# Weight-only products ahead of and between the first layers' stages, and feed-forward norms in blocks of four tiles

**Trace summary.** One profiled execution on the slowest core, in us unless ns is written; L12 is line 12 of the kernel. 1 busy time (PEld: TensorE's weight loads), 2 busy tenths in 40 slices (PEclk: granted clock), 3 DMA queues, 4 the chain that ended last, 5 costly groups with the idle time before them and its releaser, 6 DMA issues.

```text
span 2674.8 us, 34886 instructions
## 1 busy us (share of the span) xinstructions
PE 2203.2 (82%) x10182; PEld 1298.6 (49%) x10182; DVE 2150.8 (80%) x9008; ACT 1575.8 (59%) x2342; POOL 553.5 (21%) x427
## 2 busy tenths in 40 slices
PE   6599656777778758888899889999994899988997
PEld 3466333434444434455555545555552555545665
DVE  1512599999999989999898898998898989987445
ACT  1122134556666637777777777887773878785222
POOL 0000002222223213222223313322311233231000
PEclk9599667789889979999999999999997999988999
DMA  2000000000000000000000000000000000002000
GB/s 67 1 0 0 16 1 1 1 1 1 1 1 1 1 0 1 1 1 1 1 1 1 1 1 1 1 1 1 1 1 0 1 1 1 1 3 70 1 1 16
DMA packets 18072, 13.65 MB, mean 5 GB/s; under 512 B 6975, under 2 KB 15817, under 8 KB 17865
## 3 DMA queue, kind: packets, MB, share of 16 engines
q1 hardware_dynamic: 13824, 8.92, 1.3%
q10 hardware_dynamic: 4038, 2.37, 0.3%
HBM read 9.19 MB, written 2.10 MB: 4 GB/s over the span
## 4 chain that ended last, share of the span: by engine, by line
PE 46%; DVE 36%; ACT 10%; issue 4%; POOL 2%; DVEq 2%; ACTq 1%; POOLq 0%
PE bank L935 10%; DVE cand L1238 9%; PE bank L919 7%; PE bank L903 7%; DVE F L1309 5%; ACT R L630 5%; PE bank L1007 5%; PE bank L920 3%; DVE W L1268 2%; PE bank L1015 2%; ACT R L580 2%; DVE W L1267 2%; DVE R L1296 2%; DVE r L1298 2%; DVE r L1293 2%
## 5 line engine op out<-in xcount | busy, mean ns | idle before, releaser
L903 PE MATMUL bank<-hT,qT 128*128 128x512 f32 (+3 forms) x1280 | 599.6, 606 | 211.3 <-ACT R L580 118.7
L1238 DVE MAX8 cand<-R 128x8 f32<-128x12 f32 (+15 forms) x4096 | 673.9, 224 | 3.8 <-ACT R L580 3.7
L935 PE MATMUL bank<-WP,Y 128*128 128x512 f32 x1088 | 582.2, 628 | 0.5 <-ACT WP L637 0.2
L447 POOL TENSOR_TENSOR X<-R,X 128x144 f32<-128x144 f32 (+15 forms) x64 | 163.9, 2561 | 1843.0 <-ACT X L623 1843.0
L903 PEld LDWEIGHTS bank<-hT,qT 128*128 128x128 f32 x1280 | 246.9, 212 | 482.7 <-issue 202.6
L919 PE MATMUL bank<-ident,R 128*128 128x128 f32 x2176 | 436.1, 283 | 23.6 <-ACT R L630 15.9
L630 ACT ACTIVATE R<-R,negm 128x144 f32<-128x144 f32 (+15 forms) x256 | 309.6, 1211 | 183.3 <-DVEq L1393 183.3
L920 PE MATMUL bank<-nidentb,F 128*128 128x128 bf16 x2176 | 404.4, 222 | 0.0
L637 ACT ACTIVATE WP<-bank 128x512 f32<-128x512 f32 x544 | 321.3, 594 | 119.7 <-PE bank L920 109.1
L919 PEld LDWEIGHTS bank<-ident,R 128*128 128x128 f32 x2176 | 311.6, 143 | 153.4 <-issue 92.1
L580 ACT ACTIVATE R<-bank 128x1024 f32<-128x1024 f32 (+7 forms) x384 | 290.8, 772 | 141.9 <-PE bank L903 73.8
(11 more groups left out here) (244 smaller groups left out, 2753.4 us busy)
## 6 DMA issues: line engine op xcount, KB each, us to landing
R<-in_L_attn_Wkv ACTq DMA_DIRECT2D x2, 512.0 KB, 8.7
out<-X SPq DMA_DIRECT2D x1, 1024.0 KB, 5.1
R<-in_L_ffn_gate_w SPq DMA_DIRECT2D x1, 1024.0 KB, 8.0
R<-in_L_ffn_up_w SPq DMA_DIRECT2D x1, 1024.0 KB, 11.5
out<-X SPq DMA_DIRECT2D x4, 256.0 KB, 2.3
R<-in_L_attn_Wq ACTq DMA_DIRECT2D x1, 512.0 KB, 6.6
WP<-in_L_attn_Wo ACTq DMA_DIRECT2D x1, 512.0 KB, 10.7
R<-in_L_ffn_wi SPq DMA_DIRECT2D x1, 256.0 KB
```

What stands on the lines that cost most here:

```text
L447: pool.tensor_tensor(OV[i - 2][:, 0:n], S[:, k % NS, i, 0:n], OV[i - 2][:, 0:n], ALU.subtract)\
L903: last = pe.matmul(to, qT[:, k % 2, i, :], hT[:, a:b], start=True, stop=b < n, skip_group_check=True)
L935: pe.matmul(bank[6], Y[:, j, :], PT[:, (blocks_before(k) + j) % 4, :], start=(j == 0), stop=(j == k // 4))\
L1238: mark(dve.max(cand[:, :, c, i], lists(S[:, k % NS, i, 0:n], n, c)))
```

**Starting point.**

| what | value |
|---|---|
| time before, median of 3 runs | 2672.58 us (2666.22 to 2674.03) |
| the profiled execution's own time | 2676.88 us |
| its span in the trace | 2674.8 us |
| TensorE matmuls busy | 2203.2 us (82%) |
| VectorE busy | 2150.8 us (80%) |
| ScalarE busy | 1575.8 us (59%) |
| GpSimd busy | 553.5 us (21%) |
| mean granted TensorE clock | 0.904 of full speed |

**Computes.**

```python
x = x + _layernorm(_L0_attn_ref(_layernorm(x), W_qkv, b_qkv, ...))
x = x + _layernorm(_L0_ffn_ref(_layernorm(x), wi, bi, wo, bo, lora_A, lora_B, gate_w, gate_b))
x = x + _layernorm(_L1_attn_ref(_layernorm(x), Wq, Wkv, Wo, bo, pre_proj, post_proj, mem_k, mem_v))
x = x + _layernorm(_L1_ffn_ref(_layernorm(x), ...))

# first attention
qkv = x @ W_qkv + b_qkv
pq, pk = phi(q), phi(k)                     # elu + 1
kv = einsum('bshd,bshm->bhmd', pk, v)
attn = einsum('bshd,bhmd,bsh->bshm', pq, kv, z)

# second attention: q, k and v are x times weights, with 16 memory rows in front
dots = einsum('bhid,bhjd->bhij', q, k) * SCALE
dots = einsum('bhij,hk->bkij', dots, pre_proj)
# causal mask, top 64 of a row, softmax, product with v
out = out.transpose(0, 2, 1, 3).reshape(b, n, H * DH)
return out @ Wo + bo
```

**Patch.** The transposes of all weights come first on TensorE, ahead of h0. Memory scores and the first two G products stand between the queries' product and the sum of keys and values; the other two G products, M and MV stand behind the linear attention's products, ahead of h1. GpSimd scales the keys' weights in 32 pieces through a ring of eight buffers. VectorE scales the memory keys, prepares the values' weights and evicts the products for keys and values, adding their bias from a copy that a DMA spread over the partitions, so that the matmul of a row of ones with the bias is left out. The norms behind the feed-forward are taken for four tiles at a time, right behind their block, and the turned rows of a block are made behind the next block's output.

```diff
+        kvb = SA[:, 12672:12928]
-        mkS = SA[:, 2048:4096].rearrange("p (c k m) -> p c k m", c=8, k=H1)
+        mkS = BIG[:, 10256:12304].rearrange("p (c k m) -> p c k m", c=8, k=H1)
-        WkS = BIG[:, 4096:4096 + 8192].rearrange("p (r c k n) -> p r c k n", r=2, c=8, k=4)
+        WkS = BIG[:, 6160:6160 + 4096].rearrange("p (r k n) -> p r k n", r=8, k=4)
...
+            pool.wait_ge(s_pre, 1)
+            pool.wait_ge(s_drain_a, fills.drained(fills.index(("wqkv", 3))))
+            for n in range(32):
+                g, c = divmod(n, 8)
+                if g:
+
+                    if c == 7:
+                        pool.wait_ge(s_fill, fills.index(("G", g - 1)) + 1)
+                    else:
+                        pool.wait_ge(s_G, 7 * (g - 1) + c + 1)
+                pool.tensor_tensor(WkS[:, c], WkT[:, c, :].unsqueeze(1).to_broadcast([P, 4, P]),
+                                   pre_b[:, c, 4 * g:4 * g + 4].unsqueeze(2).to_broadcast([P, 4, P]), ALU.mult)\
+                    .then_inc(s_WkS, 1)
...
-            act.dma_start(rows[:, 0:256], bqkv[P:3 * P].rearrange("(a n) -> a n", a=1)).then_inc(s_w0, 16)
+            act.dma_start(kvb, bqkv[P:3 * P].rearrange("(a n) -> a n", a=1).to_broadcast([P, 2 * P])).then_inc(s_w0, 16)
...
+            drain_G(0)
+            drain_G(1)
+            drain_G(2)
+            sqrt(2)
+            drain_G(3)
+            for g in range(4):
+                drain(("M", g), M[:, 4 * g:4 * g + 4, :].rearrange("p h n -> p (h n)"))
             sqrt(3)
+            for g in range(4):
+                drain(("MV", g), MV[half(g), g // 2, :], src=lambda k: k[0:GU * MEM, :])
...
+                        drain_h2(b - 2)
+                    if b and n == 2:
+                        sqrt(2 + 2 * b, 4 * b - 4, 4 * b)
+                    if b and n == 5:
+                        sqrt(3 + 2 * b, 4 * b - 4, 4 * b)
...
+            drain_h2(2)
+            sqrt(10, 12, NT)
+            sqrt(11, 12, NT)
+            drain_h2(3)
...
+            def turn_block(which, b):
+                k = open_fill((which[0], which[1], b))
+                for i in range(4):
+                    last = pe.transpose(k[:, P * i:P * i + P], Y[:, 4 * b + i, :], ident[:, :])
+                last.then_inc(s_fill, 1)
...
-                    pe.matmul(k[:, 256 * i:256 * i + 256], hT[:, P * t:P * t + P], Wqkv_sb[:, P:3 * P], start=True, stop=False)
-                    last = pe.matmul(k[:, 256 * i:256 * i + 256], onerow[:, :], rows[:, 0:256], start=False, stop=True)
-                last.then_inc(s_fill, 1)
...
+            pe.wait_ge(s_wa, 16 * 9)
+            for b in range(6):
+                k = open_fill(("wqkv", b))
+                for i in range(4):
+                    c = 4 * (b % 2) + i
+                    last = pe.transpose(k[:, P * i:P * i + P], (Wq_r, Wk_r, Wv_r)[b // 2][:, P * c:P * c + P], ident[:, :])
+                last.then_inc(s_fill, 1)
+            k = open_fill("memk")
+            for c in range(8):
+                last = pe.transpose(k[:, MEM * c:MEM * c + MEM], mk_r[:, P * c:P * c + P], ident[0:MEM, 0:MEM])
+            last.then_inc(s_fill, 1)
+            k = open_fill("memv")
+            for c in range(8):
+                last = pe.transpose(k[:, MEM * c:MEM * c + MEM], mv_r[:, P * c:P * c + P], ident[0:MEM, 0:MEM])
+            last.then_inc(s_fill, 1)
+
+            pe.wait_ge(s_rows, 1)
+            for b in range(4):
+                turn_block(("h", 0), b)
+            pe.wait_ge(s_w0, 16 * 6)
+            pe.wait_ge(s_drain_a, fills.drained(fills.index(("h", 0, 3))))
+            for b in range(8):
+                k = open_fill(("kv", b))
+                for i in range(2):
+                    t = 2 * b + i
+                    last = pe.matmul(k[:, 256 * i:256 * i + 256], hT[:, P * t:P * t + P], Wqkv_sb[:, P:3 * P], start=True, stop=True)
+                last.then_inc(s_fill, 1)
+            for b in range(4):
+                k = open_fill(("q", b))
+                pe.matmul(k, Wqkv_sb[:, 0:P], hT[:, 512 * b:512 * b + 512], start=True, stop=True).then_inc(s_fill, 1)
+
+            k = open_fill("memscore")
+            pe.wait_ge(s_mkS, 1)
+            for c in range(8):
+                last = pe.matmul(k[:, 0:H1 * MEM], WqT[:, c, :], mkS[:, c].rearrange("p k m -> p (k m)"),
+                                 start=(c == 0), stop=(c == 7))
+            last.then_inc(s_fill, 1)
+
+            def gram(g):
+                k = open_fill(("G", g))
+                for c in range(8):
+                    pe.wait_ge(s_WkS, 8 * g + c + 1)
+                    pe.matmul(k, WqT[:, c, :], WkS[:, c].rearrange("p k n -> p (k n)"),
+                              start=(c == 0), stop=(c == 7)).then_inc(s_fill if c == 7 else s_G, 1)
+
+            gram(0)
+            gram(1)
+            pe.wait_ge(s_pk, 1)
+            k = open_fill("kvsum")
+            for t in range(NT):
+                last = pe.matmul(k[:, 0:P + 1], kvr[:, t, 0:P], kvr[:, t, P:257], start=(t == 0), stop=(t == NT - 1))
+            last.then_inc(s_fill, 1)
+            pe.wait_ge(s_pq, 1)
+            pe.wait_ge(s_kvm, 1)
+            for b in range(8):
+                k = open_fill(("att", b))
+                for i in range(2):
+                    t = 2 * b + i
+                    last = pe.matmul(k[:, 256 * i:256 * i + 144], pqT[:, P * t:P * t + P], kvm, start=True, stop=True)
+                last.then_inc(s_fill, 1)
+
+            gram(2)
+            gram(3)
+            pe.wait_ge(s_wv, 1)
+            for g in range(4):
+                k = open_fill(("M", g))
+                pe.matmul(k, hot[:, 0, :], hot[:, :, :].rearrange("p i c -> p (i c)"), start=True, stop=False,
+                          skip_group_check=True)
+                for i in range(4):
+                    c, e = divmod(4 * g + i, 2)
+                    last = pe.matmul(k[:, P * i:P * i + P], WvZ[:, c, e, :], Wo_sb[:, c, :], start=False, stop=True,
+                                     skip_group_check=True)
+                last.then_inc(s_fill, 1)
+            for g in range(4):
+                k = open_fill(("MV", g))
+                for i in range(4):
+                    c, e = divmod(4 * g + i, 2)
+                    last = pe.matmul(k[0:GU * MEM, P * i:P * i + P], mvZ[:, c, e, :], Wo_sb[:, c, :], start=True, stop=True, skip_group_check=True)
+                last.then_inc(s_fill, 1)
+
+            pe.wait_ge(s_rows, 2)
+            for b in range(4):
+                turn_block(("h", 1), b)
...
+                if b:
+                    pe.wait_ge(s_rows, 2 + b)
+                    turn_block(("h", 2), b - 1)
+            pe.wait_ge(s_rows, 6)
+            turn_block(("h", 2), 3)
...
+            dve.wait_ge(s_wa, 16 * 9)
+            link(dve.tensor_scalar(pre_b, pre_b, DH ** -0.5 * LOW, None, ALU.mult))
+            dve.sem_inc(s_pre, 1)
+            dve.wait_ge(s_drain_a, fills.drained(fills.index("memk")))
+            dve.tensor_tensor(mkS, mkT.unsqueeze(2).to_broadcast([P, 8, H1, MEM]), bc(pre_b, MEM), ALU.mult)\
+                .then_inc(s_mkS, 1)
+            dve.wait_ge(s_drain_a, fills.drained(fills.index("memv")))
+            mark(dve.tensor_copy(sm[:, 4, 0:8], WvT[:, :, P - 1]))
+            mark(dve.tensor_copy(sm[:, 5, 0:8], Wo_sb[:, :, P - 1]))
+            mark(dve.tensor_copy(sm[:, 6, 0:1], bob[:, P - 1:P]))
+            mark(dve.memset(WvZ, 0.0))
+            link(dve.memset(mvZ, 0.0))
+            for e in range(2):
+                own = slice(DH * e, DH * e + DH)
+                mark(dve.tensor_tensor(WvZ[own, :, e, :], WvT[own], bc(sm[own, 4, 0:8], P), ALU.subtract))
+                for j in range(2):
+                    m0 = MEM * (2 * j + e)
+                    mark(dve.tensor_copy(mvZ[own, j::2, e, m0:m0 + MEM], mvT[own, j::2, :]))
+            mark(dve.tensor_tensor(Wo_sb, Wo_sb, bc(sm[:, 5, 0:8], P), ALU.subtract))
+            link(dve.tensor_scalar(bob[:, :], bob[:, :], sm[:, 6, 0:1], None, ALU.subtract))
+            dve.sem_inc(s_wv, 1)
+
+            dve.wait_ge(s_w0, 16 * 6)
+            for b in range(8):
+                k = drained(("kv", b)).rearrange("p (t c) -> p t c", t=2)
+                dve.tensor_tensor(kvr[:, 2 * b:2 * b + 2, 0:256], k, kvb.unsqueeze(1).to_broadcast([P, 2, 2 * P]), ALU.add)\
+                    .then_inc(s_drain_v, 1)
...
-            dve.wait_ge(s_dve, done[0])
-            dve.wait_ge(s_drain_v, fills.drained(fills.index(("ffn0", 3))))
-            dve.wait_ge(s_drain_a, fills.drained(fills.index("memk")))
-            dve.tensor_tensor(mkS, mkT.unsqueeze(2).to_broadcast([P, 8, H1, MEM]), bc(pre_b, MEM), ALU.mult)\
-                .then_inc(s_mkS, 1)
-            for g in range(4):
-                if g >= 2:
-                    dve.wait_ge(s_fill, fills.index(("G", g - 2)) + 1)
-                for c in range(8):
-                    ins = dve.tensor_tensor(WkS[:, g % 2, c], WkT[:, c, :].unsqueeze(1).to_broadcast([P, 4, P]),
```

(158 more changed lines are left out.)

**Forecast.** In front of the loop one engine was taken to work at a time. Terms: -74 (one block's tail) + 2 (transposes between blocks) - 4 (earlier h1) - 1 (clock) = -77 us, so 2596 us, range 2580 to 2616 us.

**Outcome.** Run time went down by 2.8%.

The changed kernel took 2591.61 us (median of 4 runs, 2588.66 to 2596.91) against 2673.31 us for the kernel before (4 runs): ratio 0.9717, 95% interval 0.9688 to 0.9746, which is 81.7 us less. The profiled execution took 2588.66 us, with a span of 2586.9 us where it was 2674.8 us: 87.9 us less.

The account below looks back on a forecast made before the run.

Parts of the forecast that it names:

- bias matmuls: Keys and values ahead of h1: leaving out sixteen bias matmuls of about 1.2 us takes away 19 us.
- the sum ahead of h1: All changes ahead of h1 together: h1 expected at 108 instead of 112 us, 4 us less.
- The tail of one block: Between feed-forward and loop: 87.5 us become one block's tail, estimated at 13 us, which saves 74 us.
- the transposes between the blocks: In the feed-forward: three transposes of h2 among the blocks give back 2 us.
- The weight transposes: In front, ahead of h0: turning the weights first delays h0 by about 4 us.
- The wait ahead of the keys' sum: Memory scores and two G products, 7 us each, put about 14 us more than the old wait there.
- TensorE's idle stretch ahead of h1: The other two G products, M and MV fit TensorE's idle 24.80 us there if the clock stays up.
- by the clock: Behind the start of h1: filling the idle stretch could save up to 10 us, of which 1 was counted.
- The prediction's way to a slower kernel: GpSimd four times as long beside VectorE, about 34 us a G product, ending near 2695 us; slower 0.02.

**Why the prediction was right.**

The prediction was 2596 us, 77 us less than before; 2591.61 us and 81.7 us less were measured. The main cause is the one it named: work left the stretch between the feed-forward's last output and the loop, which shrank from 87.5 to 10.8 us, 76.8 us of the 85.9 us by which the loop starts earlier. That the moved work does not delay h1 rests on a second cause, the bias matmuls of keys and values, which the prediction sized too small: with them put back, h1 started at 124.36 us, later than the 112.06 us of the kernel before. That the sum ahead of h1 came out near the forecast was in part luck, a balance of errors told below.

- The tail of one block. The prediction was that only one block's norms would stand in that stretch, 74 us saved, with 2 us given back by the transposes between the blocks. Measured: 76.8 us saved; each interleaved transpose takes 0.5 us of TensorE, 1.0 us for the two that stand between blocks. The norms in blocks alone are worth 16.5 us of loop start: with the norms taken over all tiles again the kernel took 2604.56 us, and TensorE waited 22.76 us for them instead of 7.74 us.

- The bias matmuls, forecast at 19 us, are the mis-sized term. The forecast took sixteen matmuls of 1.2 us away and left the other sixteen at the speed of before. In the kernel before, from h0 over the keys and values (L746) and the queries (L751) to the keys' sum (L755):

```profile
20.49 3.65 PE L734 MATMUL bank<-ident,Y 128*128 128x128 f32 x16 [20.49 <-DVEq L1097]
24.92 1.19 PE L746 MATMUL bank<-WP,hT 128*128 128x256 f32 x2 [0.78 <-ACT hT L483]
...
61.68 6.06 PE L751 MATMUL bank<-hT,WP 128*128 128x512 f32 x8
73.99 6.77 PE L755 MATMUL bank<-R 128*128 128x129 f32 x32 [6.25 <-DVE R L1108]
```

In the changed kernel all products for keys and values take 7.1 us where they took 36.8 us (from 24.92 to 61.68 us), 29.6 us less, because the remaining matmuls take 0.45 instead of 1.15 us each. With the bias matmuls put back the kernel took 2609.08 us: 32 matmuls needed 33.2 us, the clock fell from full to 0.50 within the stretch though TensorE was never idle in it, and the loop started 18.7 us later. Of the step from 1.15 to 0.45 us, 1.15 to 0.63 us is the clock in that run; the rest came with the one-row matmuls at the full clock too. The Trainium skill (TensorE: Matmul & The Clock Gate, "What's actually happening") says that the clock goes by how busy the engine has been. By the trace's busy time this run differs: busy for 12.00 of 12.00 us, the engine was granted 0.50, and the measurement decides.

- The weight transposes, forecast to delay h0 by 4 us, delayed it by 8.7 us (20.49 to 29.23 us). TensorE, which now starts with the feed-forward's weights, waits for a DMA until 21.30 us and then turns weights for 8 us. About 1.6 us of the delay is another cost that was not forecast, the copy of the bias on every partition, a load of 128 KB instead of 1 KB issued by ScalarE. In the three kernels with it ScalarE is done issuing loads at 15.83 to 16.24 us and the normalized rows are ready at 21.85 to 22.25 us; in the two without it at 14.27 and 14.28 us, and at 20.29 us. With the copy and its use undone h0 started at 27.62 us. How one load delays the others is not shown.

- The wait ahead of the keys' sum was forecast to grow by 14 us and grew by 14.7 us: from the end of keys and values to the sum it took 12.3 us and takes 27.0 us. In it are 4.03 us that were not forecast, in which TensorE waits for VectorE, which first prepares the values' weights and only from 42.51 us on evicts the sums of keys and values.

- The forecast that the other two G products, M and MV fit into TensorE's idle stretch ahead of h1 held only nearly: from the keys' sum to h1 it took 38.1 us (73.99 to 112.06) and takes 39.5 us (66.19 to 105.69). The lines of ScalarE and VectorE in the changed kernel that show why, where L501 evicts M, L505 takes the square root and L1115 needs it:

```profile
100.37 0.60 ACT L501 ACTIVATE M<-bank 128x512 f32<-128x512 f32 x1 [3.41 <-PE bank L853]
100.87 0.21 ACT L505 ACTIVATE std<-mv 128x16 f32<-128x16 f32 x1
```

```profile
96.77 0.18 DVE L1109 TENSOR_SCALAR mv<-mv 128x16 f32<-128x16 f32 x1
101.11 0.25 DVE L1115 RECIPROCAL rstd<-std 128x16 f32<-128x16 f32 x1 [4.16 <-ACT std L505]
```

The variances are ready at 96.95 us, but the square root stands behind the eviction of the last M product in ScalarE's order, and TensorE makes that product at a lower clock (2.08 us where the first took 1.16 us): VectorE waits 4.16 us in front of h1, where it waited 0.28 us before. In the run with the bias matmuls put back M kept the full clock, and the same wait was 1.56 us:

```profile
119.77 0.25 DVE L1116 RECIPROCAL rstd<-std 128x16 f32<-128x16 f32 x1 [1.56 <-ACT std L505]
```

What the square root ahead of M in ScalarE's order would give was not tried.

- In sum h1 starts at 105.69 us where 108 us were forecast: 8.7 us later rows and 14.7 us more ahead of the sum, 1.6 us less from h0 to the keys, 1.4 us more behind the sum, against 29.6 us of the keys' and values' stretch. The bias gave 10.6 us more than forecast; h0 came 4.7 us later than forecast, and behind the keys' sum, where the forecast leaves 3 us less, it was 1.4 us more. These errors nearly cancel, and that is luck. From h1 to the end of the feed-forward 2.8 us are saved: 3.8 us by the clock, of which 1 us was counted, less 1.0 us for the transposes between blocks. The transposes of h1 take 1.97 instead of 3.68 us, and the small matmuls behind them begin at the full clock.

- The prediction's way to a slower kernel, GpSimd taking four times as long beside VectorE, did not come. There is contention, and it falls on both: while VectorE prepared weights, eight scaling pieces took 11.06 us on GpSimd against 8.02 us later, and VectorE's product for the memory keys took 3.15 us, against 2.29 us in the kernel without GpSimd's work beside it. That agrees with the Trainium skill (SBUF — State Buffer, "Who interferes with whom"), by which a VectorE instruction with two SBUF inputs contends with a GpSimd instruction that reads SBUF.

How the parts share the gain: undone one at a time they cost 16.5 us (norms), 18.7 us (bias) and 27.6 us (place of the weight-only work) of loop start, 62.8 of 85.9 us; the rest belongs to no part alone. Bias and norms without the move brought 58.3 us; there the keys' stretch is short, and h1 starts at 79.99 us, with TensorE idle for 24.81 us ahead of it. The move fills that idle time, and its 51.5 us off the tail are worth 27.6 us since it takes h1 back from 79.99 to 105.69 us.

**What to carry to other kernels.**

Work that depends on weights alone belongs into the idle time of the engine ahead of a dependent chain, but count what does not fit there: here half of what left the tail came back in front. Norms taken in blocks behind the blocks that feed them leave only the last block's norm ahead of the next stage. A bias added by a matmul with a row of ones should be priced with the clock of its neighbours: here sixteen such matmuls made the sixteen beside them more than twice as long, and adding the bias at the eviction removed both costs, for some 1.6 us by which its copy on every partition delayed the first rows.

**What the runs showed of the hardware.**

Alternating matmuls of 128 rows and of one row, with TensorE busy all the time, took a clock that had been full down to 0.50 (1.15 us instead of 0.63 us from one 256-column matmul to the next), and it stayed there for the remaining 29 us of the stretch; with 512-column matmuls behind them it rose again. Which property of the one-row matmuls does it is not shown, and they do not always do it: the M products, with one such matmul ahead of every four of 128 rows, lost the full clock in the changed kernel (1.16 us, then 2.08 us for the four) and kept it with the bias matmuls put back (1.16 us for every four), and the feed-forward, with one behind every eight of its output, was granted 1.00 from 136 to 236 us of the changed kernel.

The granted clock in the first stretch of a trace is not to be relied on. These are windows of the kernel before, over its keys and values:

```profile
25.00:35.00 10.00, 10.00 (x18) 4.38 (x18) 0.00 (x0) 1.20 (x2) 0.00 (x0) 1.00 0.00 0
35.00:45.00 10.00, 10.00 (x18) 4.49 (x18) 0.00 (x0) 1.20 (x2) 0.00 (x0) 1.00 0.00 0
```

They read 1.00, yet a matmul of 256 columns takes 1.21 us there, nearly the 1.22 us of the run with the bias put back, where the reading is 0.50 for that duration; at the full clock it took 0.69 us. Durations of like instructions tell the clock where the reading does not.
